# Lookup-and-interaction tower: earlier one-hots, units of the last tile transposed one block ahead, second layer of tile 2 split in two

**Profile.** The page is one execution under the profiler, slowest core; times in us unless marked ns, Lnnn a source line. Parts: engine busy times, 40 slices in busy tenths (PEclk is TensorE's granted clock), DMA queues, the critical chain, the costliest instruction groups (busy, mean ns, idle before and its releaser), DMA issues.

```text
span 108.0 us, 3633 instructions
## 1 busy us (share of the span) xinstructions
PE 98.8 (92%) x1573; PEld 85.0 (79%) x1573; DVE 60.9 (56%) x122; ACT 52.2 (48%) x98; POOL 64.8 (60%) x71
## 2 busy tenths in 40 slices
PE   3999999999899993999999999999999997679892
PEld 3688788888688792999898887997998796477890
DVE  5499999996999949399605015333026402044222
ACT  6482899499799589207001434531424321322110
POOL 6777777877878777777876777777777100000000
DMA  1899999998379998111111222211112100000000
GB/s 22 229 307 294 339 348 364 331 366 267 103 251 371 327 248 233 55 49 49 55 55 49 55 55 61 61 55 49 55 49 68 35 6 0 6 6 0 0 0 1
DMA packets 8224, 14.22 MB, mean 132 GB/s; under 512 B 2050, under 2 KB 4590, under 8 KB 8209
## 3 DMA queue, kind: packets, MB, share of 16 engines
q1 hardware_dynamic: 6289, 10.07, 29.2%
q0 software_dynamic: 1920, 3.94, 12.8%
HBM read 14.00 MB, written 0.00 MB: 130 GB/s over the span
## 4 chain that ended last, share of the span: by engine, by line
PE 82%; ACT 7%; DVE 4%; issue 4%; POOL 1%; POOLq 0%; DVEq 0%; ACTq 0%
PE ps L798 12%; PE ps L822 11%; PE ps L747 11%; PE ps L750 10%; PE ps L789 7%; PE ps L872 7%; PE ps L767 7%; PE ps L771 6%; PE ps L887 3%; PE ps L815 3%; ACT hi L356 3%; DVE lo L513 2%; ACT onehot L375 2%; PE ps L810 2%; PE ps L879 2%
## 5 line engine op out<-in xcount | busy, mean ns | idle before, releaser
L270 POOL DMA_INDIRECT rows<-in_gather_tables,index x60 | 63.1, 1052 | 18.5 <-issue 17.7
L747 PE MATMUL ps<-onehot,hi 128*128 128x512 f32 (+2 forms) x60 | 24.7, 411 | 0.4 <-ACT onehot L377 0.4
L750 PE MATMUL ps<-onehot,lo 128*128 128x512 f32 (+2 forms) x60 | 23.8, 396 | 0.0
L402 ACT ACTIVATE feat<-ps 128x384 f32<-128x384 f32 (+2 forms) x17 | 8.5, 507 | 25.5 <-PE ps L789 25.5
L531 DVE TENSOR_SCALAR onehot<-ids_rep,row_no 128x1024 fp32r<-128x1024 int32 (+2 forms) x29 | 17.9, 670 | 1.4 <-ACT ids_rep L346 1.4
L767 PE MATMUL ps<-onehot,hi 128*128 128x256 f32 (+1 forms) x64 | 16.9, 300 | 1.9 <-DVE onehot L547 1.9
L771 PE MATMUL ps<-onehot,lo 128*128 128x256 f32 (+1 forms) x64 | 15.8, 282 | 0.0
L798 PE MATMUL ps<-feat 128*32 128x26 f32 x1024 | 13.5, 194 | 2.5 <-ACT feat L402 1.8
L513 DVE TENSOR_TENSOR lo<-raw,hi 128x1024 fp32r<-128x1024 f32 (+3 forms) x15 | 14.2, 964 | 2.5 <-ACT hi L356 1.7
L798 PEld LDWEIGHTS ps<-feat 128*32 128x32 f32 x1024 | 11.3, 110 | 5.4 <-ACT feat L402 2.5
L747 PEld LDWEIGHTS ps<-onehot,hi 128*128 128x128 f32 (+2 forms) x60 | 11.6, 194 | 3.6 <-ACT onehot L377 0.8
(11 more groups left out here) (53 smaller groups left out, 92.0 us busy)
## 6 DMA issues: line engine op xcount, KB each, us to landing
raw<-in_tbl SPq DMA_DIRECT2D x8, 448.0 KB
ids_rep<-in_ids_oh SPq DMA_DIRECT2D x4, 512.0 KB, 6.8
rows<-in_gather_tables,index POOLq DMA_INDIRECT x60, 3.2
w_pairs_sb<-in_w_pairs SPq DMA_DIRECT2D x1, 702.0 KB
raw<-in_tbl SPq DMA_DIRECT2D x2, 320.0 KB, 4.9
raw<-in_tbl SPq DMA_DIRECT2D x2, 256.0 KB
w_dense_sb<-in_w_dense SPq DMA_DIRECT2D x1, 512.0 KB
w_sb<-in_w SPq DMA_DIRECT2D x1, 512.0 KB, 10.5
```

Source lines behind the costliest of these rows:

```text
L270: pool.indirect_dma_start(out=rows[:, u % ROW_BUFS, m, :], out_offset=None, in_=gather_tables, in_offset=bass.IndirectOffsetOnAxis(ap=inde ...
L747: nc.tensor.matmul(ps_lookup[g][:, j], hi[0:k, RING_AT[i] + c], matrix, start=(c == 0), stop=False)
L750: last = nc.tensor.matmul(ps_lookup[g][:, j], lo[0:k, RING_AT[i] + c], matrix, start=False, stop=(c == CHUNKS[i] - 1))
```

**Old kernel.**

| | us |
|---|---|
| time before, median of 3 runs (110.26 to 112.3) | 110.83 |
| the profiled execution, its own time | 109.83 |
| its span | 108.0 |
| TensorE busy in matmuls (1573) | 98.8 (92%) |
| GpSimd / VectorE / ScalarE busy | 64.8 / 60.9 / 52.2 |
| mean granted TensorE clock | 1.0 |
| chain of waits: TensorE's share | 82% |
| VectorE turns and packs tile 3, from, to | 96.09, 97.67 |
| second layer of tile 2 on TensorE starts (its 16 matmuls last 1.9) | 95.96 |
| the 8 dense matmuls of tile 3 behind it start, last | 97.85, 1.0 |

**Reference program.**

```python
e = jnp.stack([tbl_0[ids[:, 0]], ..., tbl_25[ids[:, 25]]], axis=1)
combined = jnp.concatenate([dense_features[:, None, :], e], axis=1)
interactions = jnp.einsum('bfd,bgd->bfg', combined, combined)
iu, ju = jnp.triu_indices(27, k=1)
z = jnp.concatenate([dense_features, interactions[:, iu, ju]], axis=1)
h = jnp.concatenate([z, dense_features], axis=1)
h = jnp.maximum(h @ W_top1 + b_top1, 0.0)      # 607 -> 512
h = jnp.maximum(h @ W_top2 + b_top2, 0.0)      # 512 -> 256
y = h @ W_top3                                 # 256 -> 1
```

**Change tried.** VectorE makes one-hot 6 of the first half ahead of `low_part(9)`, and one-hot 7 ahead of `low_part(10)`; one wait for a gather is left out. On TensorE, each unit of tile 3 is transposed one block of products earlier than before. The second layer of tile 2 is split by its output halves: one half goes between the third and the fourth block of products of tile 3, the other behind the fourth. `zt_transpose(3)` goes ahead of the third layer of tile 2. ScalarE and VectorE run their steps in a matching order.

```diff
--- before.py
+++ after.py
@@ -498,8 +498,8 @@
             unit_evacuate(18)
             unit_evacuate(19)
             unit_evacuate(20)
+            h2_first_half(2)
             pack_tile(3)
-            h2_first_half(2)
             h1_first_half(3)
             h2_first_half(3)
 
@@ -681,11 +681,11 @@
             let_gathers_in(23)
             last_one_hots(0, 4, 6)
             let_gathers_in(24)
+            last_one_hots(0, 6, 7)
             low_part(9, 0)
             let_gathers_in(25)
+            last_one_hots(0, 7, 8)
             low_part(10, 0)
-            let_gathers_in(26)
-            last_one_hots(0, 6, 8)
             let_gathers_in(27)
             last_one_hots(1, 0, 8)
             nc.vector.memset(pads(1, 2), 0.0).then_inc(pads_ready, 1)
@@ -714,8 +714,8 @@
             turn(3)
             pack_diagonals(3)
             h2_second_half(2)
+            zt_evacuate(3)
             y_evacuate(2)
-            zt_evacuate(3)
             h1_second_half(3)
             h2_second_half(3)
             y_evacuate(3)
@@ -858,13 +858,14 @@
                     elif m == M1 // 2 - 1:
                         last.then_inc(h1a_done, 1)
 
-            def layer2(t):
+            def layer2(t, m0=0, m1=M2):
                 if t == 0:
                     pe.wait_ge(w23_landed, 48)
-                pe.wait_ge(h1a_out, t + 1)
-                if t == TILES - 1:
-                    pe.wait_ge(y_out, t)
-                for m in range(M2):
+                if m0 == 0:
+                    pe.wait_ge(h1a_out, t + 1)
+                    if t == TILES - 1:
+                        pe.wait_ge(y_out, t)
+                for m in range(m0, m1):
                     for c in range(M1):
                         if m == 0 and c >= M1 // 2:
 
@@ -958,18 +959,19 @@
             unit_transpose(16)
             layer1_first_half(2)
             layer1_second_half(2)
+            unit_transpose(17)
             gram_products(3, 0)
-            unit_transpose(17)
+            unit_transpose(18)
             gram_products(3, 1)
-            unit_transpose(18)
-            gram_products(3, 2)
             unit_transpose(19)
             unit_transpose(20)
+            gram_products(3, 2)
+            layer2(2, 0, 1)
             gram_products(3, 3)
-            layer2(2)
+            layer2(2, 1, 2)
             last_layer1_dense(range(M1))
+            zt_transpose(3)
             layer3(2)
-            zt_transpose(3)
             last_layer1_pairs()
             layer2(3)
             layer3(3)
```

**Forecast.** TensorE was taken to set the end, busy for 92% of the span and holding 82% of the chain of waits. Gains of 1.7 + 2.3 + 0.3 = 4.3 us take 110.83 to 106.5 us, between 105.5 and 108.2.

**Effect.** Faster: a run takes 4.0% less time than it did.

| | before | after |
|---|---|---|
| time, median of 10 runs, us | 111.75 (110.26 to 112.83) | 106.63 (105.58 to 107.42) |
| ratio after to before | | 0.960 (95% interval 0.954 to 0.965) |
| profiled execution, its own time, us | 109.83 | 106.39 |
| its span, us | 108.0 | 104.6 |

The kernel became 4.0% faster. The ratio leaves disturbed runs out, which is why it is nearer to 1 than the quotient of the medians. Runs of the kernel before were made again beside the experiments: 27 in two batches. In 11 of them the mean granted TensorE clock was 1.0, with a median of 110.5 us; in 16 it was 0.983 to 0.985, with 111.88 to 113.33 us. At the full clock the gain is 110.5 - 106.6 = 3.9 us.

A forecast was written before the change was run, and what follows sets the result against it.

The forecast's parts named there:

- One-hots ahead of the low parts: First pass needing one-hots 6 and 7: making them before VectorE's low parts cuts TensorE's 1.88 us idle time, gaining 1.7 us.
- the strongest way to a slower kernel: Wait moves to tables 9 and 10; uncovered turning and packing cost 1.5 us or more: about 111.5 us, no separate chance.
- The gain should last: Behind the one-hots: everything follows TensorE and GpSimd's last gather is issued by about 84 us, so the 1.7 us should last.
- Transposes one block ahead: Tile 3: a block of products in between makes three waits for ScalarE's copies (0.61, 0.61, 0.57 us) vanish, gaining 2.3 us.
- a transpose step: Tile 3: start to start 1.16 us where three matmuls need about 0.35, so each wait costs nearly 0.8 us.
- Splitting the second layer and moving `zt_transpose(3)`: Kernel's end: tile 2's third layer covers the 0.39 us pairsT wait, against a new 0.2 us wait; net gain 0.3 us.
- The new wait: At the end, zt_transpose(3) must wait for VectorE by about 0.2 us.
- turning and packing: Before zt_transpose(3): covered by only 2.0 us of matmuls instead of 3.4; in the slower case costing 1.5 us and more.
- The sum: Whole kernel: 1.7 + 2.3 + 0.3 = 4.3 us gained, from 110.83 to 106.5 us.

**Why the prediction was right.**

The forecast was 106.5 us, and 106.63 us was measured. The main cause of the outcome: TensorE, the engine that sets the end, lost its idle time in two places. The first is the wait for one-hots 6 and 7, 1.93 us less from the transposes ahead of that pass to those behind it (6.55 to 4.62 us). The second is the end of the kernel, from the end of the first layer of tile 2 to the pair matmuls of tile 3 ("the end stretch" below), 2.48 us less (11.09 to 8.61 us).

Point by point:

- **One-hots ahead of the low parts, 1.7 us forecast.** Right, and a little more: 1.93 us. With VectorE's new order alone in the kernel before, the same stretch took 4.61 us, as in the kernel after. Leaving out only the gather wait left the idle 1.88 us as it was, with a time ratio of 1.001. The wait did not move to the next pass, which was the strongest way to a slower kernel.
- **The gain should last, since all behind follows TensorE.** Mostly. With VectorE's new order alone the time fell by 1.3 us at the full clock, not 1.9, and its profile has a stop of 0.88 us at 62.55 us, inside a block of products, with no engine to blame; the profile of the kernel before has 0.18 us there.
- **Transposes one block ahead, 2.3 us forecast.** The waits for ScalarE's copies vanished. What is left to count is the end stretch without a stop inside its fourth block of products, which the forecast did not know of. With the old end it is 10.54 us, in two profiles that have no such stop. With the transposes moved and the rest of the end as before it took 10.13 us, with a stop of 1.65 us, so 8.48 us without: 2.06 us less. The forecast took 0.35 us for a transpose step, and it is 0.43 to 0.48 us ahead of a block.
- **Splitting the second layer and moving `zt_transpose(3)`, 0.3 us net forecast.** The forecast's own two figures, 0.39 us of a wait covered and 0.2 us of a new one, make 0.2 and not 0.3. The new wait came as said and turning and packing cost no more than that: `zt_transpose(3)` starts 1.12 us after the start of the eight dense matmuls, which took 0.98 us before. All in all this mechanism is worth 8.48 - 8.35 = 0.13 us, where 8.35 is the end stretch of the kernel after, 8.61 us, without its stop of 0.26 us. The main worth of this part lay in what I had not seen: without it, with the other two parts in, the kernel took 107.99 us in place of 106.63, 1.4 us more.
- **What was missed.** Once the waits were gone, the last two blocks of tile 3 needed their instructions faster than they came; that this is the reason of the stops is concluded from the times of the instruction transfers. With the transposes moved and the second layer whole, TensorE stopped for 1.65 us inside the fourth block, eating most of the 2.06 us. With half of the second layer (1.09 us) ahead of that block the stop in the profile of after is 0.26 us. The half layer alone does not assure this: with the end changed and VectorE's order as before, TensorE's list is the same and the stop was 1.20 us, as the transfer of the instructions began later against TensorE's work. So the two parts alone gave 1.3 and 1.6 us, and both together 3.9. The profile of before held a hint that the forecast left standing: the fourth block in a row of 46 matmuls and one of 18, with 0.36 us between.
- **The sum.** Between the two profiles, 1.93 + 2.06 + 0.13 and 0.30 us less of the stop (0.56 to 0.26) give 4.4 us against 4.3 forecast. Against an old end without a stop it is 1.93 + 10.54 - 8.61 = 3.9 us, and the runs at the full clock give 3.9 us too. That the forecast time was met to 0.1 us is in part luck: it starts from 110.83 us, the median of three runs, where the full clock gives 110.5, and takes off 0.4 us too much. The rest of the distance between the medians (5.1 us) goes with the clock, which the forecast did not have: in 16 of 27 later runs of the kernel before its mean was 0.983 to 0.985, and in none of the 10 of the kernel after was it under 0.999.

The Trainium skill, in "Runtime: NRT & Kernel Launch", section "Instruction fetch mechanics", says that a sequencer fetches its instructions in blocks of 16 KiB, 256 instructions, one while the one before runs, and that the cost of a block's edge is mostly hidden. The trace agrees on the size: 12 packets of the instruction queue with 0.20 MB, for 1573 matmuls and as many weight loads. It disagrees on the cost in this stretch, and the measurement decides: two blocks of products are 256 instructions in 1.36 us, from the transfer's begin to the first matmul behind the stop are 2.2 to 2.5 us, and up to 1.65 us were left over as a stop.

**What to carry to other kernels.**

Order the list of a helping engine by when the bounding engine needs each result: here one swap within VectorE's list was worth 1.9 us in its stretch and 1.3 us of time by itself, and no work was saved. Where many tiny matmuls (0.0106 us each in a block of 64) follow each other without a wait, count instructions as well as time, and try larger matmuls between the blocks (here they left 0.26 us of a stop in one kernel and 1.20 us in another with the same list on TensorE); look in the profile for rows of one operation cut at a fixed place, with "issue" as the reason. A part of a change that looks like a tidy-up by its waits can carry another part: run the parts one by one before you name what paid.

**What the runs showed of the hardware that was not expected.**

**Instructions can arrive late.** The stop in the fourth block of tile 3 was 0.56 us and none with the old end (profile of before; the two with VectorE's part or the gather wait alone changed), 1.58 and 1.65 us with the transposes moved, and 1.20 and 0.26 us with the second layer split. The last two have the same list on TensorE. In one the transfer of 16 KiB of instructions began 0.8 us before the fourth block, in the other 1.6 us before it. Over these seven profiles one number sorts them: in the five with a stop TensorE reached the place (38 or 46 matmuls in) 0.8 to 2.0 us after the begin of the transfer, and went on 2.2 to 2.5 us after it; in the two without a stop it reached the place 2.4 and 2.7 us after it. A second place, before the last 11 matmuls of an earlier block of products (62.66 us in the kernel before), goes the same way in all eight profiles. Six, the kernel before among them, have a stop there: reached 1.9 to 2.1 us after the begin of a transfer, left 2.4 us after it (2.95 in the longest, the 0.88 us with VectorE's order alone). The kernel after and the one with the idle time filled have none: reached 2.5 and 3.0 us after it. What decides when a transfer begins stays open. That a late transfer causes the stop is concluded from these times and from the fixed place in the list; a kernel with instructions added to move that place alone was not run.

**The clock falls after short idle time.** Averages per stretch of the run with the end alone (from left: window, its length, busy time of TensorE, weight loads, VectorE, ScalarE and GpSimd, then the granted clock, the share of the DMA engines and GB/s), around the end of the wait of 1.88 us at 43.96 us:

```profile
43.00:44.00 1.00, 0.04 (x1) 0.04 (x1) 1.00 (x3) 1.00 (x2) 0.82 (x1) 1.00 0.77 219
44.00:45.00 1.00, 1.00 (x5) 0.99 (x6) 0.64 (x1) 0.49 (x1) 0.70 (x2) 0.61 0.17 45
45.00:46.00 1.00, 1.00 (x6) 1.00 (x6) 0.00 (x0) 0.00 (x0) 0.69 (x2) 0.50 0.06 21
46.00:47.00 1.00, 1.00 (x7) 1.00 (x6) 0.00 (x0) 0.41 (x1) 0.69 (x2) 0.50 0.24 66
47.00:48.00 1.00, 1.00 (x7) 1.00 (x7) 0.48 (x1) 0.09 (x1) 0.94 (x1) 0.68 0.29 78
48.00:49.00 1.00, 1.00 (x11) 1.00 (x10) 1.00 (x2) 0.00 (x0) 0.76 (x1) 1.00 0.26 70
```

TensorE stood idle, and just as it works again the granted clock goes to 0.50, its lower level of 1.2 GHz, and back to 2.4 GHz within four microseconds; meanwhile 6 to 7 matmuls fall into a microsecond where 11 do at the full clock. Over all kernels that have this idle time, 30 of 51 runs show a mean clock of 0.985 or less, and a run of the kernel before is then about 1.8 us longer (112.3 against 110.5 us). Of the 22 runs of kernels in which it is gone or filled, none is under 0.998. That the idle time brings the lower level, and not VectorE's order, is borne out by the kernel that changed nothing but filled it: 0 of 4 runs, where 16 of 27 of the kernel before have it. Why it does so in some executions only, no run here shows.
